# Scaling two low-rank factors on ScalarE instead of VectorE in a fused sequence-and-FFN kernel

**Profile.** One profiled execution on the slowest core, in us unless ns is written; L12 is line 12 of the kernel. 1 busy time (PEld: TensorE's weight loads), 2 busy tenths in 40 slices (PEclk: granted clock), 3 DMA queues, 4 the chain that ended last, 5 costly groups with the idle time before them and its releaser, 6 DMA issues.

```text
span 673.3 us, 8814 instructions; the slowest of 8 cores (668.7 to 673.3 us)
## 1 busy us (share of the span) xinstructions
PE 619.3 (92%) x2857; PEld 280.5 (42%) x2914; DVE 342.2 (51%) x365; ACT 283.9 (42%) x353; POOL 184.2 (27%) x225
## 2 busy tenths in 40 slices
PE   1899896889887998999999999999999999999995
PEld 0344342434333443444444444444444444444442
DVE  0649976986699997787663212243412222000232
ACT  1356652457798848932066610026650004441000
POOL 5314332444221000223342373234410233000130
PEclk9989997989899999999999999999999999999998
DMA  8999999766666889776634301224200211000111
GB/s 112 173 254 298 223 270 336 273 228 199 210 249 196 335 253 279 256 168 210 210 127 134 117 32 62 94 94 157 94 32 32 89 68 63 1 0 1 63 62 63
DMA packets 20498, 102.99 MB, mean 153 GB/s; under 512 B 2659, under 2 KB 2787, under 8 KB 17510
## 3 DMA queue, kind: packets, MB, share of 16 engines
q1 hardware_dynamic: 18582, 91.94, 40.2%
q0 software_dynamic: 1872, 10.49, 9.6%
HBM read 91.93 MB, written 20.97 MB: 168 GB/s over the span
## 4 chain that ended last, share of the span: by engine, by line
PE 74%; DVE 8%; issue 6%; DMA 4%; ACT 3%; POOL 2%; another core or an unknown queue 1%; DVEq 0%; POOLq 0%; ACTq 0%
PE pO L793 31%; PE pF L772 29%; PE pF L683 4%; DMA xr<-xTt 4%; PE pF L750 2%; PE pF L707 2%; DVE samax L1088 2%; PE pF L793 2%; DVE srb L1081 2%; ACT ub L910 2%; DVE wfc L1140 1%; PE pO L707 1%; PE pO L741 1%; PE pF L721 1%
## 5 line engine op out<-in xcount | busy, mean ns | idle before, releaser
L772 PE MATMUL pF<-ybuf,wfc 128*128 128x512 bf16 x1002 | 226.1, 380 | 1.2
L793 PE MATMUL pO<-wpj,G 128*128 128x512 bf16 x942 | 217.4, 379 | 2.1 <-DVE lnr L1205 1.2
L975 ACT ACTIVATE G<-pF,sv,sscal 128x512 bf16<-128x512 f32 x128 | 99.2, 775 | 200.4 <-PE pF L772 197.3
L772 PEld LDWEIGHTS pF<-ybuf,wfc 128*128 128x128 bf16 x1024 | 100.2, 98 | 120.3 <-issue 1.7
L793 PEld LDWEIGHTS pO<-wpj,G 128*128 128x128 bf16 x960 | 93.8, 98 | 113.8 <-issue 1.6
L1205 DVE SCALAR_TENSOR_TENSOR lnr<-pO,sscal,lnr 128x1024 f32<-128x1024 f32 x13 | 16.7, 1283 | 180.1 <-PE pO L793 171.0
L683 PE MATMUL pF<-xr,win 128*128 128x512 bf16 x314 | 74.4, 396 | 20.1 <-DMA xr<-xTt 16.8
L683 PEld LDWEIGHTS pF<-xr,win 128*128 128x128 bf16 x320 | 31.6, 101 | 62.3 <-issue 29.4
L599 POOL TENSOR_SCALAR lnr<-lnr,rs,nb 128x1024 f32<-128x1024 f32 x14 | 16.7, 1192 | 103.5 <-DMA lnr<-aspill 64.7
L1081 DVE TENSOR_TENSOR_SCAN srb<-decay,carry,ub 128x512 f32<-128x512 f32 x32 | 40.0, 1275 | 7.8 <-ACT ub L910 4.9
L910 ACT ACTIVATE ub<-pF,cbb,cb 128x512 bf16<-128x512 f32 x40 | 30.8, 769 | 30.7 <-PE pF L683 30.7
(11 more groups left out here) (104 smaller groups left out, 522.5 us busy)
## 6 DMA issues: line engine op xcount, KB each, us to landing
rawp<-wpjP SPq DMA_DIRECT2D x9, 2048.0 KB, 10.9
rawq<-wfcQ SPq DMA_DIRECT2D x8, 2048.0 KB, 30.5
rre<-wpjP SPq DMA_DIRECT2D x16, 512.0 KB, 17.2
lnr<-xtok SPq DMA_DIRECT2D x14, 512.0 KB, 4.6
aspill<-lnr SPq DMA_DIRECT2D x14, 512.0 KB, 3.6
lnr<-aspill SPq DMA_DIRECT2D x14, 512.0 KB, 3.3
yout<-lnr SPq DMA_DIRECT2D x13, 512.0 KB, 2.6
xr<-xTt POOLq DMA_DIRECT2D x5, 1024.0 KB, 18.8
```

The source lines that it names most:

```text
L772: mm = t.matmul(fb(n), qdst(q)[:, k, 128 * m:128 * m + 128], ybuf[tt][:, k, :], start=(k == 0), stop=(k == NCH - 1))
L793: return t.matmul(pR(b)[:, 512 * h:512 * h + 512], G[:, gslot(m), 128 * (b % 4):128 * (b % 4) + 128], pdst(m)[:, 512 * h:512 * h + 512], s ...
L975: s.activation(G[:, p, :], fb(n), AF.Gelu, bias=col(C_BFC, m), scale=sscal[:, 1:2]).then_inc(f_free, 1)
```

**Timings so far.**

- time, median of 3: 677.62 us (676.71 to 678.34)
- profiled execution, slowest core (0): 673.3 us
- the other cores' spans: 668.7 to 672.4 us
- TensorE matmul busy: 619.3 us, 92%
- VectorE busy: 342.2 us, 51%
- ScalarE busy: 283.9 us, 42%
- granted TensorE clock, 146 to 151 us, core 0: 0.66
- granted TensorE clock, 146 to 151 us, cores 1 to 5: 1.00
- VectorE busy, 182 to 237 us, core 0: 51.43 us of 55

**Computes.**

```python
# layer 1: linear, scan over the sequence, linear, LayerNorm
h = x @ W_in.T + b_in                      # 1024 -> 1024
s[t] = s[t-1] * decay + B_p * h[t];  y = C_p * s
x = layernorm(x + (layernorm(y @ W_out.T + b_out) * gamma + beta))
# layer 2: FFN with 8-bit fake quantization and LoRA (rank 16, SCALING = 2)
scale = max|W| / 127
Wq = clip(round(W / scale), -128, 127) * scale
lin(x, W, b, A, B) = x @ Wq.T + b + 2 * (x @ A.T) @ B.T
x = layernorm(x + lin(gelu(lin(x, W_fc, ...)), W_proj, ...))   # 1024 -> 4096 -> 1024
```

**Modification.** ScalarE scales both halves of `la`, in its own order of work: for w = 0 after the square of block 2, ahead of `pass1_fc(0, 0)`; for w = 1 after the last gelu of the first 512 tokens, ahead of `pass1_pj(0)`. VectorE forms a third column pair of scales, 254/max. The rest of the diff puts waits and transfers into functions; among these the wait for the scaled `la` (w = 1) in the load queue moves from chunk 21 of the reloaded projection weights to chunk 17.

```diff
-        sscal = sb("sscal", [128, 4], F32)
+        sscal = sb("sscal", [128, 6], F32)
...
                 def load_again(i):
                     place, nth = AGAIN[i]
...
+                    elif i == 17:
+                        q.wait_ge(s_la, 4)
...
-                for i in range(17, 21):
+                load_oct2()
+                for i in range(17, 23):
                     load_again(i)
-                q.wait_ge(s_la, 4)
-                load_again(21)
-                load_again(22)
...
+                def scale_la(w):
+
+                    s.wait_ge(s_scal, w + 1)
+                    s.wait_ge(d_la, 16 * (w + 1))
+                    if w:
+                        s.wait_ge(k_full, 32)
+                    else:
+                        s.wait_ge(c_la, 1)
+                    for g in range(2):
+                        rows = slice(64 * g, 64 * g + 64) if w else slice(32 * g, 32 * g + 32)
+                        to = slice(0, 64) if w else rows
+                        s.activation(la[to, D * g:D * g + D], araw[rows, :], AF.Identity,
+                                     scale=sscal[rows, 4 + w:5 + w]).then_inc(s_la, 1)
...
                 z_square(2)
-                s.wait_ge(s_scal, 1)
+                scale_la(0)
                 for j in range(4):
                     pass1_fc(0, j)
...
                     gelu(0, p)
-                s.wait_ge(s_scal, 2)
+                scale_la(1)
                 for i in range(NFCH):
                     pass1_pj(i)
...
+                    v.tensor_single_scalar(sscal[:, 4 + w:5 + w], sscal[:, 2 * w:2 * w + 1], 254.0, ALU.mult)
                     v.tensor_single_scalar(sscal[:, 2 * w:2 * w + 1], sscal[:, 2 * w:2 * w + 1], 127.0,
                                            ALU.mult).then_inc(s_scal, 1)
-                    v.wait_ge(s_scal, w + 1)
-                    v.wait_ge(d_la, 16 * (w + 1))
-                    if w:
-                        v.wait_ge(k_full, 32)
-                    r = sscal[:, 2 * w:2 * w + 1]
-                    if w == 0:
-                        v.wait_ge(c_la, 1)
-                        for g in range(2):
-                            v.tensor_scalar(la[32 * g:32 * g + 32, D * g:D * g + D], araw[32 * g:32 * g + 32, :],
-                                            r[32 * g:32 * g + 32, :], 2.0, ALU.mult, op1=ALU.mult
-                                            ).then_inc(s_la, 1)
-                    else:
-                        for g in range(2):
-                            v.tensor_scalar(la[0:64, D * g:D * g + D], araw[64 * g:64 * g + 64, :],
-                                            r[64 * g:64 * g + 64, :], 2.0, ALU.mult, op1=ALU.mult
-                                            ).then_inc(s_la, 1)
```

More of the change, by code:

```diff
@@ L281, in _, with load_sv, load_bout @@
             def _(q):
[L282 to L285, removed]
-                def load_q(n):
+                def load_sv():
+                    q.dma_start(out=sv[:], in_=cvec).then_inc(d_const, 16)
+                def load_bout():
+                    q.wait_ge(c_nh, 2)
+                    for p in (0, 32, 64):
+                        q.dma_start(out=lnr[0][p:p + 1, :], in_=bout).then_inc(d_bout, 16)
@@ new lines, in load_ids, with load_gb @@
+                def load_ids():
+                    q.dma_start(out=idb[:], in_=identb).then_inc(d_idb, 16)
+                    q.dma_start(out=onb[:], in_=onesb).then_inc(d_idb, 16)
+                    q.dma_start(out=idf[:], in_=identf).then_inc(d_idb, 16)
+                def load_gb():
+                    q.wait_ge(c_bsp, 1)
+                    q.dma_start(out=bbc[:], in_=bet.broadcast_to([128, D])).then_inc(d_gb, 16)
+                    q.dma_start(out=gbc[:], in_=gam.broadcast_to([128, D])).then_inc(d_gb, 16)
@@ new lines, in load_gb2, with load_afc, load_apj @@
+                def load_gb2():
+                    q.wait_ge(h_full, 2 * NFCH)
+                    q.dma_start(out=gbc2[:], in_=gam.broadcast_to([128, D])).then_inc(d_gb2, 16)
+                    q.dma_start(out=bbc2[:], in_=bet.broadcast_to([128, D])).then_inc(d_gb2, 16)
+                def load_afc():
+                    q.wait_ge(s_carry, WG)
+                    q.wait_ge(s_yc, 32)
+                    q.dma_start(out=araw[:], in_=afc4).then_inc(d_la, 16)
+                def load_apj():
+                    q.wait_ge(s_la, 2)
+                    q.dma_start(out=araw[:], in_=apj4).then_inc(d_la, 16)
@@ new lines, in load_oct2, with load_bpb @@
+                def load_oct2():
+                    q.wait_ge(k_free, 32)
+                    q.wait_ge(d_p[2], 16)
+                    q.dma_start(out=rawp[2][:].rearrange("p c n -> p (c n)"), in_=wpjP[2]).then_inc(d_p[2], 16)
+                def load_bpb():
+                    q.wait_ge(f_full, fcg(1, 0))
+                    q.dma_start(out=bpb[:], in_=bpj.broadcast_to([128, D])).then_inc(d_bp, 16)
+                def load_q(n):
+                    if n == 0:
+                        q.wait_ge(d_win[4], 16)
+                        q.wait_ge(d_x[XSLOT[1]], 16)
+                    elif n == 2:
+                        q.wait_ge(f_full, 8)
+                    elif n == 3:
+                        q.wait_ge(f_full, 16)
+                    elif n == 4:
+                        q.wait_ge(f_full, 24)
+                    elif n > 5:
+                        q.wait_ge(f_full, WG)
@@ L297, in load_x @@
                         q.wait_ge(e_full, 8)
+                    elif b < 2:
+                        q.wait_ge(c_bsp, 1)
+                    if b in (8, 9):
+                        q.wait_ge(h_free, 2 * 26)
                     q.dma_start(out=xsl(b)[:], in_=xtok[b]).then_inc(d_xb[xs_no(b)], 16)
@@ L311, in load_o @@
                     q.wait_ge(d_os[j % 2], 16 * (j // 2 + 1))
+                    if b == NHALF:
+                        q.wait_ge(h_free, 2 * NFCH)
                     if b > NHALF:
@@ L335, in load_again @@
                     place, nth = AGAIN[i]
+                    if i in (12, 13, 14):
+                        q.wait_ge(l_add, NHALF)
+                    elif i == 15:
+                        q.wait_ge(l_xb, NHALF)
+                    elif i == 16:
+                        q.wait_ge(t_full, NHALF)
+                    elif i == 17:
+                        q.wait_ge(s_la, 4)
+                    elif i == 23:
+                        q.wait_ge(f_full, fcg(1, 0))
                     if nth:
@@ L345, in load_a @@
                 def load_a(b):
-                    if b in (2, 3):
+                    if b < 2:
+                        q.wait_ge(d_sp[b], 16 * 3)
+                        q.wait_ge(l_zb, NHALF)
+                    elif b in (2, 3):
                         q.wait_ge(h_free, 2 * (25 + b))
@@ L357, in store, with store_last @@
                     q.dma_start(out=yout[128 * b:128 * b + 128, :], in_=asl(b)[:]).then_inc(d_out[AS[b]], 16)
-                q.wait_ge(d_win[4], 16)
-                q.wait_ge(d_x[XSLOT[1]], 16)
+                def store_last():
+                    for h in range(2):
+                        q.wait_ge(e_out, NB + h)
+                        q.dma_start(out=yout[128 * NB - 128:128 * NB, 512 * h:512 * h + 512],
+                                    in_=asl(NB - 1)[:, 512 * h:512 * h + 512]).then_inc(d_out[1], 16)
+                load_sv()
+                load_bout()
                 load_q(0)
                 load_q(1)
[L364 to L367, removed]
+                load_ids()
                 load_q(2)
-                q.wait_ge(f_full, 16)
                 load_q(3)
-                q.wait_ge(c_bsp, 1)
                 load_x(0)
                 load_x(1)
-                q.dma_start(out=bbc[:], in_=bet.broadcast_to([128, D])).then_inc(d_gb, 16)
-                q.dma_start(out=gbc[:], in_=gam.broadcast_to([128, D])).then_inc(d_gb, 16)
+                load_gb()
                 load_q(5)
-                q.wait_ge(f_full, 24)
                 load_q(4)
-                q.wait_ge(f_full, WG)
                 load_q(6)
@@ L382, in _ @@
                 spill_o(8)
-                q.wait_ge(s_carry, WG)
-                q.wait_ge(s_yc, 32)
-                q.dma_start(out=araw[:], in_=afc4).then_inc(d_la, 16)
+                load_afc()
                 spill_o(9)
@@ L400, in _ @@
                 spill_o(14)
-                q.wait_ge(s_la, 2)
-                q.dma_start(out=araw[:], in_=apj4).then_inc(d_la, 16)
+                load_apj()
                 spill(3)
@@ L417, in _ @@
                 load_p(7)
-                q.wait_ge(l_add, NHALF)
                 load_again(12)
@@ L422, in _ @@
                 load_again(14)
-                q.wait_ge(l_xb, NHALF)
                 load_again(15)
-                q.wait_ge(t_full, NHALF)
                 load_again(16)
-                q.wait_ge(k_free, 32)
-                q.wait_ge(d_p[2], 16)
```

(167 more changed lines are left out.)

**After the run.** The kernel now needs 1.0% more time.

The changed kernel takes 684.77 us (median of 4 runs, before 677.57), a ratio of 1.0103 with a 95% interval of 1.0076 to 1.0130. That is 7.0 us, with 5.1 to 8.8 in the interval. Some runs of a kernel have the cores of a die at a lower clock and take far longer (here one of the four, 736.87 us); the medians given in this document count them, the ratios and their intervals do not. The profiled execution spans 683.9 us on its slowest core, now core 1; core 0, the slowest of before, is the fastest with 675.5.

A forecast was written before the change was run, and what follows sets the result against it. The prediction took TensorE, 92% busy, to bound the kernel around both places of the change. Its terms summed as 2.4 + 0.9 + 1.6 - 0.6 = +4.3 us, giving 681.9 us, range 678.8 to 684.8.

The forecast's parts named there:

- The second scaling: Ahead of the projection loop: ScalarE scales after the last gelu, so fold and matmuls come later, +2.4 us on every core.
- The slow stretch behind that wait: Behind TensorE's idle of over 3 us at the projection weights: matmuls at half speed, half of 1.7 us booked, +0.9 us.
- The first scaling: At the fc weights: block 2's cast is delayed, TensorE's transposes come about 2.1 us later, most let through, +1.6 us.
- The relief of core 0: At the fc weights: core 0 loses VectorE's 3.70 us and TensorE's 2.42 us wait; slowest core gains little, -0.6 us.
- Reloaded projection chunks 17 to 20: Reload of projection weights: waits for the scaled factor, some 9 us later, but ScalarE needs it near 278, counted 0.

**Why the prediction was right in direction and low in size.**

The forecast was +4.3 us (681.9 us, range 678.8 to 684.8), and +7.0 us was measured. That 684.77 us lies in the range, by 0.03 us, is luck: the slow clock behind the second wait and the first scaling as a whole were both sized well below what they measured.

The main cause: ScalarE does the scaling in its own order of work, at two points where TensorE waits for what ScalarE does next, and each of the two waits can drop TensorE's clock behind it. With both scalings put back on VectorE, and with them only the extra scales gone, the time is that of before (ratio 0.9995, 0.9981 to 1.0009). With only the second on ScalarE it is 1.0056 (+3.8 us), with only the first 1.0041 (+2.8 us); together 1.0103 (+7.0 us).

1. The second scaling makes everything behind the last gelu of the first 512 tokens 2.4 us later: right. VectorE had scaled beside that gelu; ScalarE does the gelu itself and so scales after it, in 2.30 us. From the start of the last gelu to the first projection matmul it is 5.64 us instead of 3.23, and TensorE's wait for the factor is 3.3 us instead of 1.3.

2. The slow stretch behind that wait was put at half of 1.7 us. This term was too small. The loop over the projection weights grew from a median of 54.5 us to 56.4 (+1.9 instead of the +0.9 booked), and no core had less than 56.0: the slow stretch came on all eight cores, and on some of them it cost 3.1 us (57.6), not 1.7. Before, with waits of 1.3 and 1.2 us at the same place, one core alone had 56.1. With TensorE kept busy through the wait the granted clock stayed at 1.00 and the loop took 54.7 us. The Trainium skill ("TensorE: Matmul & The Clock Gate", "Loop structure matters more than you think") shows as the bad case a loop with a long DMA wait between matmuls, in which TensorE goes cold and the matmul runs cold. The trace agrees for a wait that comes once and is for another engine: 0.43 us a matmul behind the waits of 3.33 and 1.31 us, and 0.22 us with these waits cut to some 0.5.

3. The first scaling delays the cast of block 2, and with it the transposes, by some 2.1 us: right in mechanism, measured as a wait of 2.3 us on all eight cores. The prediction let 1.6 us of it through and counted no slow stretch behind it. That was the second term too small, in both parts. On cores with the full clock the stage from the maxima to the first fc matmul took 40.2 us instead of 37.8 to 38.4, so 1.8 to 2.4 us came through. And on some cores the next eight matmuls took 2.9 to 3.5 us instead of 1.89: on four with the first scaling alone on ScalarE, and on two in the changed kernel, the two that ended last in its profile. The same scaling, moved behind that cast and still ahead of the fold that needs it, left no such wait, and the stage to the first fc matmul was no longer than before (38.4 us against 39.1).

4. The relief of core 0, where VectorE's first scaling had taken 3.70 us and TensorE had waited 2.42 us behind it, was booked as -0.6 us, since other cores end close to it. The relief was there: on core 0 the stage to the first fc matmul fell from 42.7 to 40.2 us, while the median of the cores rose from 39.1 to 41.5. But in the profile of the changed kernel core 0 ends first (675.5 us), 8.4 us ahead of the slowest, so the relief counted for nothing in the slowest core's time. (Of the other cores of before, three ended 2.2 to 4.6 us ahead of core 0, not within 1 to 2 us of it.) Points 3 and 4 together were booked at +1.0 us and measured at +2.8 (1.7 to 3.8 in the interval); points 1 and 2 at +3.3 and measured at +3.8 (2.4 to 5.1).

5. Reloaded projection chunks 17 to 20 now also wait for the scaled factor, and this was counted as 0: right. With that wait kept and both scalings back on VectorE the time did not move, and ScalarE waited 10.2 us for reloaded chunks on core 1 where it had waited 9.9.

How far the clock's part goes in all is estimated from the kernel with TensorE kept busy at both waits by matmuls that nobody reads: 1.0062 instead of 1.0103, so about 2.8 of the 7.0 us were slow clock, which leaves 4.2 for the waits themselves. The two ratios come from separate comparisons, each with the kernel before beside it, and by their intervals the 2.8 us could be 0.7 to 4.9. How it divides between the two places is open. In stage medians the loop is 1.7 us shorter, on every core, and this is the filling. The stage to the first fc matmul is 0.8 us shorter in the median, but around its end are slow stretches that the filling does not touch, on five cores of the changed kernel and on four of the filled one, so its 0.8 us is not shown to come from the filling.

**What to carry to other kernels.**

Before moving an instruction to a less busy engine, look at what stands behind it in that engine's queue and who waits for that: here 4.6 us of extra work on an engine that was 42% busy cost the kernel 7.0 us, and with the first half of that work placed a few instructions later its stage was no longer than before. Work that used to run beside the receiving engine's last instruction becomes serial with it. And price a new wait of TensorE at the wait plus a slow stretch: here up to 1.6 us more behind a wait of 2.3 us, on some cores, and 1.5 to 3.1 us more behind waits of 3.3 and 1.3 us, on all. Since the slowest core counts, a stretch that only some cores suffer can count for more than its mean.

**What the hardware showed beside this.**

ScalarE took 1.13 to 1.15 us for 1024 elements a partition whether 32 or 64 partitions were scaled; VectorE took 0.74 to 0.75 us for either, where nothing held it. The Trainium skill ("ScalarE: Activation LUTs", "What ACT_TABLE_LOAD costs") gives a fixed part of some 280 ns and 0.833 ns an element for such an instruction with one pointer operand on 128 partitions, an estimate of 1.13 us; the trace agrees, on 32 and 64 partitions.

On core 0, in each of the three kernels with the first scaling on VectorE, the second of VectorE's two instructions took 2.73 to 2.93 us instead of 0.74, while GpSimd was adding `bbc` to a block. Timeline of the kernel with only the second scaling on ScalarE, core 0:

```profile
143.41 3.69 DVE L1193 TENSOR_SCALAR la<-araw,sscal 32x1024 bf16<-32x1024 f32 x2 [0.24 <-DVE sscal L1183]
144.21 2.34 POOL L596 TENSOR_TENSOR lnr<-lnr,bbc 128x1024 f32<-128x1024 f32 x1 [4.42 <-DMA lnr<-xtok]
...
148.57 0.38 PE L751 MATMUL pO<-bsp,onb 128*128 128x512 bf16 x1 [2.01 <-DVE lnr L1259]
```

VectorE ends at 147.10, 0.55 us behind the end of GpSimd's instruction at 146.55; in the kernel before it is 145.23 behind 144.69. The Trainium skill ("SBUF — State Buffer", "Who interferes with whom") says that GpSimd and some VectorE instructions share a port pair as an exclusive lock, the later one waiting for the whole instruction; the trace agrees in these three cases in that VectorE's instruction ends 0.54 to 0.55 us behind GpSimd's. Which of the two began first it does not settle: in two of the three VectorE's has the earlier recorded start, by 0.02 and 0.04 us. That the lock is the cause was not tested by a run of its own. On cores 6 and 7 of the kernel before the order was the other way: VectorE's second instruction had begun first, by 0.27 and 0.13 us, and kept its 0.74 us, and GpSimd's addition took 2.70 and 2.83 us instead of 2.35.
